# The shared MLP's weights are split on GpSimd, not on ScalarE and VectorE

**Profile.** The page is one execution under the profiler, slowest core; times in us unless marked ns, Lnnn a source line. Parts: engine busy times, 40 slices in busy tenths (PEclk is TensorE's granted clock), DMA queues, the critical chain, the costliest instruction groups (busy, mean ns, idle before and its releaser), DMA issues.

```text
span 994.8 us, 12836 instructions
## 1 busy us (share of the span) xinstructions
PE 977.3 (98%) x4304; PEld 803.5 (81%) x4304; DVE 580.7 (58%) x819; ACT 447.6 (45%) x702; POOL 0.2 (0%) x4
## 2 busy tenths in 40 slices
PE   6999999999999999999999999999999999999997
PEld 5878778777888888888788888887888888888885
DVE  6787887665555545554555564555454555564554
ACT  3555655443444444444444444444344434443442
POOL 0000000000000000000000000000000000000000
PEclk9999999999999999999999999999999999999999
DMA  8532322111112211122111212111211121112000
GB/s 328 214 115 76 127 95 96 64 64 64 64 64 75 74 64 64 58 86 70 52 67 64 66 67 80 64 64 67 85 64 64 64 85 64 64 64 84 33 1 22
DMA packets 17429, 78.29 MB, mean 79 GB/s; under 512 B 3408, under 2 KB 3664, under 8 KB 17360
## 3 DMA queue, kind: packets, MB, share of 16 engines
q1 hardware_dynamic: 16928, 77.41, 22.2%
q10 hardware_dynamic: 432, 0.01, 0.0%
HBM read 73.23 MB, written 4.19 MB: 78 GB/s over the span
## 4 chain that ended last, share of the span: by engine, by line
PE 94%; DVE 3%; ACT 1%; issue 1%; DMA 0%; DVEq 0%; SPq 0%; ACTq 0%
PE ps_first L313 10%; PE ps_out L313 10%; PE ps_first L315 10%; PE ps_first L314 10%; PE ps_out L315 10%; PE ps_out L314 10%; PE ps_second L314 10%; PE ps_second L315 10%; PE ps_second L313 10%; PE ps_mix L313 1%; PE ps_mix L315 1%; PE ps_mix L314 1%; PE ps_mix L390 1%; DMA raw<-mix_w_in 0%; ACT hidden_hi L538 0%
## 5 line engine op out<-in xcount | busy, mean ns | idle before, releaser
L538 ACT ACTIVATE hidden_hi<-hidden 128x512 fp32r<-128x512 f32 x224 | 141.6, 632 | 339.3 <-DVE hidden L694 203.8
L621 DVE TENSOR_TENSOR hidden_lo<-hidden,hidden_hi 128x512 fp32r<-128x512 f32 x224 | 155.1, 693 | 156.5 <-ACT hidden_hi L538 156.5
L694 DVE SCALAR_TENSOR_TENSOR hidden<-ps_second,top_w,gated 128x512 f32<-128x512 f32 x128 | 96.1, 751 | 167.7 <-PE ps_second L315 161.9
L529 ACT ACTIVATE gated<-ps_first 128x512 f32<-128x512 f32 x192 | 114.9, 598 | 168.4 <-PE ps_first L315 168.4
L621 DVE TENSOR_TENSOR ring_lo<-raw,ring_hi 128x768 fp32r<-128x768 f32 x160 | 153.2, 957 | 6.1 <-ACT ring_hi L502 0.3
L502 ACT ACTIVATE ring_hi<-raw 128x768 fp32r<-128x768 f32 x160 | 133.1, 832 | 0.0
L313 PE MATMUL ps_first<-xs_hi,ring_hi 128*128 128x512 f32 x320 | 125.1, 391 | 3.2 <-DVE xs_lo L621 1.8
L313 PE MATMUL ps_out<-hidden_hi,ring_hi 128*128 128x512 f32 x320 | 124.8, 390 | 1.5 <-DVE x L675 1.5
L314 PE MATMUL ps_first<-xs_lo,ring_hi 128*128 128x512 f32 x320 | 124.6, 389 | 0.0
L315 PE MATMUL ps_first<-xs_hi,ring_lo 128*128 128x512 f32 x320 | 124.6, 389 | 0.0
L315 PE MATMUL ps_out<-hidden_hi,ring_lo 128*128 128x512 f32 x320 | 124.5, 389 | 0.0
(11 more groups left out here) (74 smaller groups left out, 1215.0 us busy)
## 6 DMA issues: line engine op xcount, KB each, us to landing
raw<-geglu_w_in SPq DMA_DIRECT2D x64, 768.0 KB, 4.3
raw<-swiglu_w_in SPq DMA_DIRECT2D x16, 768.0 KB, 4.4
out<-x SPq DMA_DIRECT2D x7, 512.0 KB, 2.9
raw<-shared_w_in SPq DMA_DIRECT2D x4, 768.0 KB, 4.5
x<-x_in SPq DMA_DIRECT2D x1, 2560.0 KB, 13.1
raw<-mix_w_in SPq DMA_DIRECT2D x4, 512.0 KB, 6.3
x<-x_in SPq DMA_DIRECT2D x3, 512.0 KB, 10.0
out<-x SPq DMA_DIRECT2D x2, 256.0 KB, 2.0
```

Source lines behind the costliest of these rows:

```text
L529: act.activation(gated[:, j % 2, :], ps_first[:, j % 2, :], ACT.Gelu_apprx_tanh)\
L538: act.activation(hidden_hi[:, j % 2, :], hidden[:, j % 2, :], ACT.Copy).then_inc(hid_hi_done, 1)
L621: return dve.tensor_tensor(out_lo, whole, hi.bitcast(F32), ALU.subtract)
L694: last = dve.scalar_tensor_tensor(out=to, in0=second, scalar=top_w[:, b, k:k + 1], in1=gate, op0=ALU.mult, op1=ALU.mult)
```

**Old kernel.**

| what | value |
|---|---|
| measured time | 996.62 us, median of 3 (996.42 to 997.12) |
| the profiled execution's own time | 996.62 us |
| its span in the trace | 994.8 us |
| TensorE matmul busy | 977.3 us, 98% |
| VectorE busy | 580.7 us, 58% |
| ScalarE busy | 447.6 us, 45% |
| GpSimd busy | 0.2 us, 4 instructions |
| chain that ended last | TensorE 94%, VectorE 3%, ScalarE 1%, issue 1% |

**Reference program.**

```python
# L0: per-sample mixed linear
w_bot = einsum('bg,got->bot', y, weight * mask)
x = x + einsum('bnt,bot->bno', x, w_bot) + bias
# L1: SwiGLU of one expert, e = argmax(y), hidden size 512
x = x + (silu(x @ W_up[e].T + b_up[e]) * (x @ W_gate[e].T + b_gate[e])) @ W_down[e].T + b_down[e]
# L2: GeGLU, hidden size 1024: the top 2 of 8 experts, weighted, and one shared MLP for all samples
mlp = lambda x, g, u, d: (gelu(x @ g) * (x @ u)) @ d
x = x + sum(w_k * mlp(x, *expert_k) for k in top2(softmax(y))) + mlp(x, shared_gate, shared_up, shared_down)
# L3: base linear with the sample's mixture of LoRA pairs
x = x + x @ W_base.T + b_base + 2.0 * einsum('bter,eor,be->bto', einsum('btc,erc->bter', x, As), Bs, y)
```

**Change tried.** A block for GpSimd is added. It waits for each of the four shared chunks, copies all 1536 columns into `shared_hi`, and subtracts into `shared_lo`. The ScalarE and VectorE versions, eight half chunks each, are removed; the semaphore counts go from half chunks to chunks, and the argument `pair`, which served them alone, goes away.

```diff
             def load_shared(i):
 
-                wait(sp, shared_lo_done, CHUNK * i)
+                wait(sp, shared_lo_done, i)
                 sp.dma_start(raw_chunk[:, RAW_SLOTS, :], shared_w_in[i]).then_inc(shared_landed, 16)
...
+        @block.gpsimd
+        def _(pool):
+
+            with pool.Fori(0, GEGLU_TILES // CHUNK) as i:
+                pool.wait_ge(shared_landed, 16 * (i + 1))
+                pool.tensor_copy(shared_hi[:, i, :], raw_chunk[:, RAW_SLOTS, :]).then_inc(shared_hi_done, 1)
+
+                pool.wait_ge(shared_hi_done, i + 1)
+                pool.tensor_tensor(shared_lo[:, i, :], raw_chunk[:, RAW_SLOTS, :],
+                                   shared_hi[:, i, :].bitcast(F32), ALU.subtract).then_inc(shared_lo_done, 1)
...
-                        pe.wait_ge(shared_lo_done, GEGLU_TILES)
+                        pe.wait_ge(shared_lo_done, GEGLU_TILES // CHUNK)
...
-            def split_shared(pair, half):
-
-                act.wait_ge(shared_landed, 16 * (pair + 1))
-                at = pair
-                if not isinstance(pair, int):
-                    act.reg_mov(shared_pair, pair)
-                    at = act.snap(shared_pair, min_val=0, max_val=GEGLU_TILES // CHUNK - 1)
-                tile = slice(half * TILE_W, (half + 1) * TILE_W)
-                act.activation(shared_hi[:, at, tile], raw_chunk[:, RAW_SLOTS, tile], ACT.Copy)\
-                   .then_inc(shared_hi_done, 1)
...
-                    if layer == SWIGLU and parity == 1 and j >= 2:
-                        split_shared(pair, j - 2)
...
-            def split_shared(pair, half):
-
-                dve.wait_ge(shared_hi_done, CHUNK * pair + half + 1)
-                tile = slice(half * TILE_W, (half + 1) * TILE_W)
-                rest(shared_lo[:, pair, tile], raw_chunk[:, RAW_SLOTS, tile], shared_hi[:, pair, tile])\
-                    .then_inc(shared_lo_done, 1)
...
-                    if layer == SWIGLU and parity == 1 and j >= 2:
-                        split_shared(pair, j - 2)
```

More of the change, by code:

```diff
@@ L123, in for_samples @@
 def for_samples(engine, step):
-    step(0, 0, 0)
+    step(0, 0)
     with engine.Fori(0, (BATCH - 2) // 2) as i:
-        step(2 * i + 1, 1, i)
-        step(2 * i + 2, 0, i)
-    step(LAST, LAST % 2, (BATCH - 2) // 2)
+        step(2 * i + 1, 1)
+        step(2 * i + 2, 0)
+    step(LAST, LAST % 2)
 def build(nc, x_in, cond_in, mixer_parts_in, mix_w_in, mask_in, mix_bias_in, swiglu_w_in,
@@ L424, in walk @@
                     down_product(layer, b, j)
-            for_samples(pe, lambda b, parity, pair: walk(SWIGLU, b, parity))
-            for_samples(pe, lambda b, parity, pair: walk(GEGLU, b, parity))
+            for_samples(pe, lambda b, parity: walk(SWIGLU, b, parity))
+            for_samples(pe, lambda b, parity: walk(GEGLU, b, parity))
             mixed_linear(1, LAST)
@@ L436, in _ @@
             input_sample = act.alloc_register("input_sample")
-            shared_pair = act.alloc_register("shared_pair")
             act.wait_ge(route, 2 * BATCH + 1)
@@ L538, in split_hidden, with walk @@
                 act.activation(hidden_hi[:, j % 2, :], hidden[:, j % 2, :], ACT.Copy).then_inc(hid_hi_done, 1)
-            def walk(layer, b, parity, pair):
+            def walk(layer, b, parity):
                 for j in range(TILES[layer]):
@@ L574, in _ @@
             split_weights(SWIGLU, 0, 0, 1)
-            for_samples(act, lambda b, parity, pair: walk(SWIGLU, b, parity, pair))
-            for_samples(act, lambda b, parity, pair: walk(GEGLU, b, parity, pair))
+            for_samples(act, lambda b, parity: walk(SWIGLU, b, parity))
+            for_samples(act, lambda b, parity: walk(GEGLU, b, parity))
             split_mix_x(1, LAST)
@@ L797, in _ @@
             normalise()
-            for_samples(dve, lambda b, parity, pair: walk(SWIGLU, b, parity, pair))
-            for_samples(dve, lambda b, parity, pair: walk(GEGLU, b, parity, pair))
+            for_samples(dve, lambda b, parity: walk(SWIGLU, b, parity))
+            for_samples(dve, lambda b, parity: walk(GEGLU, b, parity))
             add_out(GEGLU, LAST)
```

**Estimate beforehand.** TensorE was taken to bound the kernel in the first layer. From 996.6 us, less 1.5 us gained, plus holds of 4 to 8 us, came 999 to 1003 us; the lower half was chosen: 1000.0 us, range 994.8 to 1005.0.

**Outcome.** New time over old: 1.0085, so slower.

The changed kernel takes 1005.62 us (median of 4, 1004.26 to 1007.73) against 996.77 us before (median of 4): ratio 1.0085, 95% interval 1.0073 to 1.0098. It is slower by 8.85 us. Over all 28 executions on record of the changed kernel the median is 1005.2 us. The profiled execution has a span of 1001.5 us, 6.7 us more than before, so its trace holds most of the loss and not all of it.

A forecast was written before the change was run, and what follows sets the result against it.

The forecast's parts named there:

- The main cause: First layer's stretch: GpSimd instructions reading SBUF hold up VectorE's subtractions of two SBUF tiles, costing TensorE 4 to 8 us.
- GpSimd's price: Double-width GpSimd subtraction: 1.5 to 2 times VectorE's 1.9 us, some 3 to 4 us, after a copy of about 2 us.
- the four holds: First layer: each hold of 3 to 4 us costs TensorE 1 to 2 us, four times, or 4 to 8 us.
- the 995.1 us without holds: Strongest opposing case: the engines share SBUF without holds, so only the 1.5 us gain from 996.6 us is left.
- a margin of 2 us: VectorE's free time per tile: 18 matmuls take about 4.1 us; hidden, its copy and its subtraction take 2.1 us.
- TensorE's granted clock: First layer's stretch: TensorE busy 166.0 of 167.5 us at the full granted clock; no loss of clock was forecast.
- the upper end of the prediction's sum, 1003 us: Four holds of 4 to 8 us, less the 1.5 us gained, give 999 to 1003 us.
- the four waits for the add into `x`: First layer: TensorE waits 1.5 us in four pieces for VectorE's add; removing the shared splits gains at most that.

**Why the prediction was right on the direction and wrong on the size.**

The prediction was 1000.0 us with a range up to 1005.0 us; measured were 1005.62 us.

- **The main cause was named rightly.** The prediction had GpSimd hold up VectorE's subtractions of two SBUF tiles, and that is what made the kernel slower. While a GpSimd subtraction of 3.5 to 3.9 us ran, such a VectorE subtraction stood still: twice it took 4.2 us in place of 0.96 us, and TensorE waited behind it. At the four places TensorE's waits came to 7.2 us. Moving nothing but the start of the same four GpSimd instructions, to where VectorE next reads PSUM, gave 995.74 us; starting them where VectorE's next two instructions subtract SBUF tiles gave 1007.92 us. With each GpSimd instruction cut into eight pieces, the kernel took 996.62 us, no more than before the change (997.12 us).
- **GpSimd's price was estimated closely.** Estimated were 3 to 4 us for a subtraction and about 2 us for a copy; measured were 3.48 to 3.95 and 1.47 to 1.62 us. The factor of 1.5 to 2 over VectorE's rate came from no row of the kernel before. By the Trainium skill, page "GPSIMD Engine Reference", section "Elementwise — side-by-side cycle accounting", with 4497 ns for an addition of 2048 columns, it is an estimated 3.4 us for 1536; the trace has 3.5 us where VectorE isn't in the way.
- **The failing step was putting the cost of the four holds in the lower half of 4 to 8 us, as holds "may partly overlap waits".** The forecast of 1000.0 us leaves them 4.9 us above the 995.1 us without holds. Measured were 7.2 us of waits (1.72 + 0.40, 1.56, 1.69 and 1.84), and 8.0 us counted as the next point does, the top of the term. A transfer's landing and the end of the copy set the start, and all four fell ahead of a subtraction that TensorE needed. The forecast weighed the length of a hold against a margin of 2 us and never asked where in VectorE's order it would begin. With ScalarE still making the high parts, four GpSimd subtractions of 3.5 us began where VectorE's next work was a product that reads PSUM. They held VectorE's next subtraction for 1.4 us or less each, TensorE's waits in the stage were 1.8 us, and the kernel took 997.58 us, ratio 1.0004 (0.9995 to 1.0014).
- **A wait costs more than its row says.** At one of these waits the gap between matmul starts was 2.08 us at a wait of 1.69 us, against a usual 0.23 us: 1.85 us lost. Five waits make 0.8 us more, 8.0 us in all.
- **A second term stood at nothing: TensorE's granted clock.** Even the upper end of the prediction's sum, 1003 us, is 2.6 us short of the measured time. Of 28 executions of the changed kernel 24 had a mean granted clock of 0.996 to 0.998, with a median of 1005.3 us; the four at 1.000 have 1003.8 us. The median difference, 1.5 us, fits a short fall of the clock; the kernel before had 1.000 in nearly all executions, with a lowest of 0.999. The fall itself was seen in the kernel with the badly placed starts (the one of 1007.92 us), whose mean was 0.998 too and where it cost 1.5 us, but not in the profiled execution of this one. So that the clock cost the changed kernel 1.5 us is inferred and not shown.
- **The gain was there, and undersized.** Forecast were 1.5 us for the four waits for the add into `x`. With the two engines' split cut to 32 of 768 columns, so that most of it was left out, and no GpSimd work beside it, the kernel took 994.14 us against 997.12 us, 3.0 us less. Counted from start to start of the matmuls the four waits were 2.1 us; the other 0.9 us stay open. So the relief was real and more than swallowed by the holds.

The sum: 8.0 us of stalls less 2.1 us (the old waits, counted in the same way) is 5.9 us of the profiled execution's 6.7 us; about 0.2 us more is a later start of the stage (the add into `x` at 32.87 us, before 32.64), and 0.6 us stay open. About 1.5 us of clock, if the inference holds, then account for most of the 2.2 us between 6.7 and 8.85 us.

**What to carry to other kernels.**

Idle GpSimd isn't free help for VectorE: ask of each GpSimd instruction that reads SBUF which VectorE instruction with two SBUF inputs comes next, and whether TensorE stands behind that one. Cut the instruction into pieces shorter than the margin, or start it on an event after which VectorE reads PSUM. In no version was the gain large: the best one, with the starts well placed, took 995.74 us against 997.05 us before. A start set by a transfer's landing can fall anywhere, so price it by the worst place and not by the mean.

**What the runs showed of the hardware that was not expected.**

The hold works both ways: the same GpSimd subtraction took 3.51 us where VectorE was not subtracting at its start and 3.94 us where it was (in the kernel with the badly placed starts VectorE's `hidden_lo` ran from 68.71 to 69.40 us, GpSimd's subtraction from 68.83 us). Pieces of 192 columns took from 595 to 1323 ns, which fits the two engines taking turns.

TensorE's clock fell once, for some 3.4 us, after a row of stalls. The kernel with the badly placed starts, 1007.92 us, in windows of 2 us (busy time and count by engine, then granted clock, DMA share and GB/s):

```profile
78.00:80.00 2.00, 0.65 (x3) 0.19 (x1) 2.00 (x2) 0.00 (x0) 0.87 (x1) 1.00 0.99 406
80.00:82.00 2.00, 1.48 (x5) 1.19 (x6) 1.30 (x3) 1.02 (x2) 0.00 (x0) 0.87 0.59 227
82.00:84.00 2.00, 2.00 (x6) 1.61 (x5) 1.30 (x2) 1.04 (x2) 0.00 (x0) 0.50 0.00 0
84.00:86.00 2.00, 2.00 (x8) 1.58 (x8) 0.72 (x1) 0.00 (x0) 0.00 (x0) 0.78 0.69 209
86.00:88.00 2.00, 2.00 (x11) 1.64 (x10) 1.30 (x3) 1.93 (x4) 0.00 (x0) 1.00 0.44 184
```

And its timeline from the last of the waits, beside it:

```profile
80.53 0.47 PE L325 MATMUL ps_first<-xs_hi,ring_hi 128*128 128x512 f32 x1 [1.87 <-DVE ring_lo L619]
...
81.58 0.63 PE L326 MATMUL ps_first<-xs_lo,ring_hi 128*128 128x512 f32 x1
82.00 0.63 PE L327 MATMUL ps_first<-xs_hi,ring_lo 128*128 128x512 f32 x1
...
84.56 0.55 PE L327 MATMUL ps_second<-xs_hi,ring_lo 128*128 128x512 f32 x1
84.95 0.39 PE L325 MATMUL ps_out<-hidden_hi,ring_hi 128*128 128x512 f32 x1
```

TensorE had waited 0.35 us at 73.3, 0.35 us at 76.6 and 1.87 us up to 80.53 us. From about 81.5 us on (worked out from the 0.87 of its window) the granted clock is 0.50, the level of 1.2 GHz, matmuls start 0.43 us apart and last 0.63 us in place of 0.39 us, and at 85 us it is back at 2.4 GHz. The eight steps from the start at 81.58 to that at 84.95 us took 3.4 us in place of 8 x 0.23 = 1.8 us: 1.5 us lost, on top of the stalls themselves. But the same waits came twice more in this execution, 0.35, 0.35 and 1.87 us up to 123.68 us and 0.35, 0.35 and 1.90 us up to 165.28 us, and there the granted clock stayed at 1.00. So these waits alone don't bring the fall about, and what decides it stays open.
